# Softmax row sums on VectorE instead of ScalarE's running sums, in a fused attention and mixture-of-experts kernel

**Trace summary.** One profiled execution on the slowest core, in us unless ns is written; L12 is line 12 of the kernel. 1 busy time (PEld: TensorE's weight loads), 2 busy tenths in 40 slices (PEclk: granted clock), 3 DMA queues, 4 the chain that ended last, 5 costly groups with the idle time before them and its releaser, 6 DMA issues.

```text
span 575.0 us, 11052 instructions
## 1 busy us (share of the span) xinstructions
PE 508.4 (88%) x3280; PEld 369.8 (64%) x3281; DVE 301.8 (52%) x852; ACT 288.6 (50%) x939; POOL 364.3 (63%) x473
## 2 busy tenths in 40 slices
PE   1887999999999999999989998945989999999950
PEld 1665677778777777777767766823645666565630
DVE  6674665656556555656546577563553443333321
ACT  5464566666666666666656665532533333333310
POOL 5228667666876775777757653244288888888860
PEclk9689999999999999999989999865999999999995
DMA  8940020020200200200500003104045555555557
GB/s 296 218 192 35 2 101 2 6 95 0 96 4 0 100 0 0 101 2 1 210 2 1 1 20 112 37 3 144 21 78 84 80 90 78 91 78 91 80 60 228
DMA packets 22405, 40.90 MB, mean 71 GB/s; under 512 B 3698, under 2 KB 17652, under 8 KB 22356
## 3 DMA queue, kind: packets, MB, share of 16 engines
q1 hardware_dynamic: 13348, 27.78, 14.4%
q0 software_dynamic: 9024, 12.71, 13.7%
HBM read 29.87 MB, written 11.66 MB: 72 GB/s over the span
## 4 chain that ended last, share of the span: by engine, by line
PE 48%; POOL 21%; issue 15%; DVE 7%; DMA 4%; ACT 3%; SPq 1%; POOLq 1%; DVEq 0%; ACTq 0%
PE psum L774 13%; POOL prob L1515 8%; POOL rot L1504 7%; PE psum L796 6%; PE psum L477 4%; PE psum L563 3%; PE psum L588 3%; PE psum L478 3%; PE psum L479 3%; PE psum L575 3%; POOL att_hi L1436 2%; POOL rot L1506 2%; PE psum L759 2%; ACT prob L894 2%; PE psum L538 2%
## 5 line engine op out<-in xcount | busy, mean ns | idle before, releaser
L1515 POOL TENSOR_TENSOR prob<-prob,rinv 128x256 f32<-128x256 f32 (+1 forms) x128 | 103.2, 828 | 70.4 <-DVE rinv L1127 70.4
L894 ACT ACTIVATE prob<-psum,nmax 128x128 f32<-128x128 f32 (+1 forms) x256 | 103.9, 422 | 52.2 <-DVE nmax L1120 52.2
L1504 POOL TENSOR_TENSOR rot<-rc,rs_ 128x160 f32<-128x160 f32 x128 | 63.7, 523 | 58.0 <-DVE rs_ L1110 57.5
L774 PE MATMUL psum<-exp_w,xtT 128*128 x188 | 93.3, 620 | 1.0 <-ACT xtT L993 0.4
L1567 POOL DMA_INDIRECT acc<-o_sb,token x47 | 73.9, 1572 | 17.2 <-issue 8.3
L1120 DVE TENSOR_REDUCE nmax<-psum 128x2 f32<-128x256 f32 (+1 forms) x128 | 65.3, 553 | 24.3 <-PE psum L563 23.8
L1393 DVE TENSOR_TENSOR act_sb<-psum,sil 128x256 f32<-128x256 f32 x47 | 19.9, 424 | 79.4 <-ACT sil L1006 79.4
L563 PE MATMUL psum<-kT,qT 64*128 64x128 f32 (+1 forms) x512 | 60.0, 353 | 0.0
L902 ACT ACTIVATE pT<-psum 128x768 f32<-128x768 f32 x64 | 51.8, 810 | 12.3 <-PE psum L575 12.3
L588 PE MATMUL psum<-pT,v_sb 128*64 128x256 f32 (+1 forms) x512 | 56.5, 342 | 0.0
L575 PE MATMUL psum<-sm,prob 128*128 128x128 f32 x384 | 55.2, 280 | 0.7 <-POOL prob L1515 0.7
(11 more groups left out here) (191 smaller groups left out, 1034.8 us busy)
## 6 DMA issues: line engine op xcount, KB each, us to landing
exp_w<-in_expw SPq DMA_DIRECT2D x16, 768.0 KB, 6.3
att_raw<-in_attw SPq DMA_DIRECT2D x8, 640.0 KB, 3.9
total<-acc SPq DMA_DIRECT2D x8, 256.0 KB, 4.5
rows_out<-pay SPq DMA_DIRECT2D x4, 272.0 KB, 4.1
xTs<-in_xT SPq DMA_DIRECT2D x4, 256.0 KB, 5.0
acc<-y SPq DMA_DIRECT2D x4, 256.0 KB, 2.2
res<-total SPq DMA_DIRECT2D x4, 256.0 KB, 3.2
rows_early<-pay SPq DMA_DIRECT2D x3, 256.0 KB, 2.2
```

What stands on the lines that cost most here:

```text
L774: mm = pe.matmul(psum[:, UP_BANK + par, :], xtT[:, par, k, :], exp_w[:, bass.ds(e, 1), 0:2, k, :], start=k == 0, stop=k == KD - 1)
L894: ins = act.activation(prob[:, p, h, keys], psum[:, S_BANK + h, keys], ACT.Exp, bias=nmax[:, p, t, h:h + 1], accum_out=rsum[:, p, t, h:h + 1])
L1504: pool.tensor_tensor(r[:, t, 0:GH + 1, a, :], c[:, t, :, a, :], s[:, t, :, 1 - a, :], ALU.add)
L1515: ins = pool.tensor_tensor(pr, pr, rinv[:, p, t, :, None].to_broadcast([P, 2, w]), ALU.mult)
```

**Old kernel.**

| what | value |
|---|---|
| time, median of 3 runs | 574.86 us (573.67 to 577.6) |
| the profiled execution | 577.03 us, span 575.0 us |
| PE (TensorE) busy | 508.4 us, 88% |
| DVE (VectorE) busy | 301.8 us, 52% |
| ACT (ScalarE) busy | 288.6 us, 50% |
| POOL (GpSimd) busy | 364.3 us, 63% |
| exponentials, line 894, ACTIVATE | 256, mean 422 ns |
| reads of the running sums, line 894 | 256, mean 208 ns |
| normalisation on POOL, line 1515 | 128, mean 828 ns |

**Reference program.**

```python
scores = jnp.einsum('bqhd,bkhd->bhqk', q, k) / np.float32(np.sqrt(HEAD_DIM))
scores = jnp.where(causal[None, None], scores, jnp.float32(-1e+30))
attn = jax.nn.softmax(scores, -1)
o = jnp.einsum('bhqk,bkhd->bqhd', attn, v).reshape(B, S, NHEADS * HEAD_DIM)
x = x + o @ wo
```

**Change tried.** ScalarE's exponentials no longer keep a running sum. VectorE instead sums the written probabilities of a pair of heads with two `tensor_reduce` instructions (128x2x128 and 128x2x256 elements, float32 in SBUF), waits for its own result through a new semaphore, and then takes the reciprocal as before.

```diff
@@
+        rsum_set = sem("rsum_set")
@@
                     for h in range(2):
                         ins = act.activation(prob[:, p, h, keys], psum[:, S_BANK + h, keys], ACT.Exp,
-                                             bias=nmax[:, p, t, h:h + 1], accum_out=rsum[:, p, t, h:h + 1])
+                                             bias=nmax[:, p, t, h:h + 1])
                 ins.then_inc(exp_set, 1)
@@
             def inverse(i, g, b, c, p):
                 dve.wait_ge(exp_set, 2 * i + p + 1)
+                for t in range(2):
+                    ins = dve.tensor_reduce(rsum[:, p, t, :], prob[:, p, :, t * P:t * P + (t + 1) * P], X, ALU.add)
+                ins.then_inc(rsum_set, 1)
+                dve.wait_ge(rsum_set, 2 * i + p + 1)
                 dve.reciprocal(rinv[:, p, :, :], rsum[:, p, :, :]).then_inc(inv_set, 1)
```

**Forecast.** The prediction took TensorE to bound attention. It added 5.6 us over seven heads and about 2 us in the last steps, 7.6 us in all on 575 us, giving 582.5 us with a range of 575.5 to 592 us.

**Outcome.** The edit cost 1.7% of the run time.

The kernel with the change takes 585.42 us (584.26 to 587.37), against 576.2 us for the kernel before, run beside it. The ratio is 1.0169, with a 95% interval of 1.0125 to 1.0213: 1.7% slower. Its profiled execution took 585.47 us, with a span of 583.6 us; that of before had 575.0 us, so the two traces differ by 8.6 us.

What follows compares the result with a forecast made beforehand.

Steps and rivals of the forecast that it cites:

- TensorE sets the pace and ScalarE's relief buys nothing: In attention, TensorE is busy 59.82 of 60 us, so relieving ScalarE by itself was expected to gain nothing.
- The inverse 0.6 us later: Hand-over from VectorE to GpSimd: each pair's inverse was expected 0.5 + 0.1 = 0.6 us later.
- The first pair hidden: In each step, the first pair's later inverse was expected to hide while GpSimd is still on the rotary addition.
- Seven heads of 0.2 + 0.6 us: Stalls of TensorE behind the low part's split (0.2 us) and output weights' split (0.6 us), 5.6 us over seven heads.
- The other steps: The other two attention steps of four were expected to absorb the later inverse.
- The end, about 2 us: Last steps of attention, where VectorE also prepares the routing: expected to add about 2 us.
- The sum: Whole kernel: the forecast losses together, 7.6 us, for a predicted time of 582.5 us.

**Why the prediction was right.**

**The main cause** of the slowdown is the hand-over of the second pair of heads. VectorE's two reductions stand between ScalarE's exponentials and GpSimd's normalisation, the inverse comes 0.69 us later, and in two of four steps GpSimd has too little slack for that before the rotary addition on which TensorE waits: these steps grew by 0.14 and 0.68 us, 6.0 us in all. With the second pair's sums alone moved to VectorE the kernel took 583.62 us (ratio 1.0108), with the first pair's alone 577.4 us (1.0034, not distinguishable from none), and with the same 64 us of VectorE work done ahead of the wait for the exponentials 575.89 us (0.9966). The last step of attention adds 2.9 us, by a path of its own.

**TensorE sets the pace and ScalarE's relief buys nothing: right.** ScalarE lost 22.6 us of busy time, and the steps without a split kept their 9.9 us.

**The inverse 0.6 us later: right in kind, 0.09 us short.** It was put together from exponentials that end 0.5 us earlier and reductions with a wait of 1.1 us. The reductions from start to reciprocal took 1.05 us. The exponentials of a pair, 1.70 us before (206.85 to 208.55 us) and 1.35 us after, ended only 0.35 us earlier: each read of the running sum, 0.21 us long, had cost only 0.09 us, as it ran under the next exponential. The first term was off by 0.15 us and the second by 0.07 us the other way, so the result stayed close. The Trainium skill, page "VectorE: DVE Perf Modes", section "Rules for kernel authors", says to expect the 1x rate of a `tensor_reduce`, the slowest operation of the engine. The traces agree that sums from SBUF run at the same rate as maxima from PSUM: 256 elements more cost 262 ns (414 to 676) and 257 ns (423 to 680). That it is the slowest operation they do not bear out: a sum over 128x512 elements took 676 ns, additions of that size 663 to 692 ns.

**The first pair hidden: right in the regular steps.** With the first pair's sums alone on VectorE none of them was longer than before. The last step was, by 0.88 us.

**Seven heads of 0.2 + 0.6 us: right.** The steps behind the low part's split grew by 0.14 us and those behind the output weights' split by 0.68 us, where the whole 0.69 us arrived. That is 0.82 against 0.8 us a head; the steady part lost 6.0 us in the trace against 5.6 predicted. The closeness is partly luck: a delay of 0.69 us less the slack of 0.42 us would make 0.27 us behind the low part's split, and 0.14 us was measured. Nor are the seven heads alike: the first grew by 0.87 us in its low-part step, with 0.36 us given back in the next, and in the last TensorE waits for the split itself, where the full 0.69 us arrives. When the second pair's sums were given back in just those steps, both kinds returned to 9.9 and 10.0 us. The other steps took the delay up, as forecast.

**The end, about 2 us: right in kind, undersized.** The term was given without a working, for VectorE's routing work in the last steps. The last step grew by 2.92 us, and it returned to 13.16 us when ScalarE kept the sums in the last three steps. VectorE's load there does cost time: the first pair's sums alone made the last step 0.88 us longer, and as much unused work ahead of the hand-over 0.69 us, because the maxima and so the exponentials come later. The second pair's sums alone made it 0.71 us longer, by the low part of the attention output, which stands in VectorE's order behind them. With both, TensorE waited 0.44 us more for exponentials and 2.37 us instead of 1.31 us for the low part, 1.5 us in all. What no term held is that its granted clock then stood at 0.50 for some 3 us: the twelve matmuls of the output product started 0.21 us apart instead of 0.12 us, about 1.2 us in all. The Trainium skill, page "TensorE: Matmul & The Clock Gate", section "What's actually happening", says that the gate has two states, 1.2 and 2.4 GHz, and is set by how busy TensorE has been of late. The traces agree on the two levels, 0.50 and 1.00. Whether the longer wait brought the lower clock stays open: at this place both waits of 2.37 us were followed by it and none of 1.25 to 2.09 us, but in the step where TensorE waits for the last weights, a wait of 1.86 us was followed by it in two traces of three and one of 2.53 us was not.

**The sum.** The prediction was 582.5 us, and the kernel took 585.42 us, beside 576.2 us for the kernel before, 1.3 us above the median that the prediction started from. The loss is 9.2 us by medians where 7.6 was forecast. In the traces the steady steps add 6.0 us, the last step adds 2.9 us, and the step that waits for the last weights takes 0.8 us off, which makes 8.1 us of the 8.6 us. That 0.8 us is chance: the change made the step 0.69 us longer, but the trace of the kernel before had lost about 1.5 us in it to the lower clock, and that of the kernel after nothing. With the clock alike there, the steady part would be 6.7 us against the 5.6 of the forecast. The rest is not pinned down: the start of attention and the expert tiles (179.4 to 181.2 us to the end) vary by as much from trace to trace.

**What to carry to other kernels.**

Moving work from one engine with slack to another with slack is not free if it stands in a hand-over: count the delay of what comes out, and follow it to the place where the engine that sets the pace waits for it. A step-by-step distance of one instruction that occurs once a step shows such a loss far more sharply than the total time. If a reduction must be on VectorE, it cost nothing here where the next user is late anyway (the first pair's, outside the last step), so such a change can be made by halves. Slack has to be looked up stage by stage: the same VectorE work was free in the regular steps and cost 0.7 to 0.9 us in the last one. And before a longer step is put down to a change, compare the granted clock of the two stretches: here it moved one step by 1.5 to 2.7 us whatever the change.

**What the runs showed of the hardware.**

The read of ScalarE's running sum has a record of 0.21 us but cost only about 0.09 us each, since it overlaps the next exponential; its busy time overstates what its removal brings. The granted clock behind a wait of TensorE was not settled by the length of the wait. Before the output product of the last step, both waits of 2.37 us were followed by 0.50 and the five of 1.25 to 2.09 us by 1.00 (windows of 2.8 us). Before the products with the last weights, of four waits of 1.83 to 1.86 us two were followed by 1.00 and two by a mean of 0.66 over 5 us, and of three of 2.53 to 2.55 us one by 1.00, one by 0.67 and one by 0.50.
